# Second-layer matmuls ahead of the transposes in each turn of the expert tile pipeline

**Profiler page.** How to read it: one execution, slowest core, us unless ns; L and a number is a source line. 1 busy time by engine, 2 the same in 40 slices (tenths; PEclk the granted TensorE clock), 3 DMA queues, 4 the chain that set the end, 5 groups by cost and what they waited for, 6 DMA issues and landing times.

```text
span 778.9 us, 12441 instructions
## 1 busy us (share of the span) xinstructions
PE 643.6 (83%) x3556; PEld 372.4 (48%) x3556; DVE 563.0 (72%) x1214; ACT 482.6 (62%) x808; POOL 244.6 (31%) x368
## 2 busy tenths in 40 slices
PE   4302896997889999999989899999999958967991
PEld 4301785886643323333359423333333847756881
DVE  6700675697569999999935699999999247744872
ACT  4100654454569989999932589999999135533650
POOL 3473243244203535211101014521111013573441
PEclk9999999899989999999999699999999979988996
DMA  9999210200489311110044812211100500131313
GB/s 222 214 273 337 69 37 19 63 28 14 161 252 134 105 55 55 50 46 15 1 157 168 351 55 75 80 63 55 47 9 22 166 4 17 40 100 43 90 35 82
DMA packets 57408, 74.17 MB, mean 95 GB/s; under 512 B 5707, under 2 KB 42708, under 8 KB 56576
## 3 DMA queue, kind: packets, MB, share of 16 engines
q1 hardware_dynamic: 52352, 64.93, 29.7%
q0 software_dynamic: 4992, 8.45, 3.6%
HBM read 45.21 MB, written 29.96 MB: 97 GB/s over the span
## 4 chain that ended last, share of the span: by engine, by line
PE 67%; DVE 10%; DMA 7%; issue 6%; ACT 3%; DVEq 2%; SPq 2%; POOL 1%; POOLq 0%; ACTq 0%
PE ps L619 29%; PE ps L607 10%; PE ps L526 8%; PE ps L514 5%; DMA slots<-blank 4%; PE ps L640 4%; DVE pre L1047 3%; DVEq L1039 2%; PE ps L504 2%; PE ps L505 2%; PE ps L506 2%; DVE ef L1121 2%; ACT gel L746 1%; DMA xs<-slots 1%; DVE xt L1003 1%
## 5 line engine op out<-in xcount | busy, mean ns | idle before, releaser
L1121 DVE TENSOR_SCALAR_CACHE_REDUCE ef<-ps 128x1024 f32<-128x1024 f32 x256 | 306.9, 1214 | 13.3 <-PE ps L607 7.5
L804 ACT ACTIVATE ef<-ef,nmax 128x1024 f32<-128x1024 f32 x256 | 294.0, 1149 | 25.4 <-DVE ef L1121 19.3
L619 PE MATMUL ps<-ef,vs 128*64 128x512 f32 x1024 | 251.4, 612 | 1.4 <-issue 0.8
L1047 DVE TENSOR_TENSOR pre<-ps,b1bc 128x512 f32<-128x512 f32 x92 | 99.6, 1084 | 57.2 <-PE ps L506 36.1
L1283 POOL DMA_INDIRECT picked<-ysb,xs x92 | 90.0, 978 | 160.8 <-DVE ysb L1060 156.1
L1308 POOL TENSOR_TENSOR vs<-V,rsum 128x128 f32<-128x128 f32 x128 | 51.0, 399 | 270.5 <-DVE rsum L1127 270.5
L619 PEld LDWEIGHTS ps<-ef,vs 128*64 128x64 f32 x1024 | 63.6, 137 | 124.9 <-issue 111.5
L607 PE MATMUL ps<-qs,ks 64*128 64x512 f32 x512 | 100.9, 455 | 6.2 <-DVE ef L1121 5.7
L753 ACT ACTIVATE hts<-ps 128x512 f32<-128x512 f32 x92 | 54.8, 596 | 74.9 <-PE ps L514 74.8
L526 PE MATMUL ps<-e,hts 128*128 x736 | 100.9, 282 | 0.0
L607 PEld LDWEIGHTS ps<-qs,ks 64*128 64x128 f32 x512 | 41.2, 189 | 111.1 <-DVE ef L1121 102.2
(11 more groups left out here) (117 smaller groups left out, 592.4 us busy)
## 6 DMA issues: line engine op xcount, KB each, us to landing
qs<-qk_parts SPq DMA_DIRECT2D x32, 256.0 KB
ks<-qk_parts SPq DMA_DIRECT2D x32, 256.0 KB
slots<-blank SPq DMA_DIRECT2D x4, 1483.5 KB, 23.2
xs<-slots SPq DMA_DIRECT2D x20, 258.0 KB, 6.0
b1bc<-in_b SPq DMA_DIRECT2D x2, 2048.0 KB, 20.8
e<-in_w SPq DMA_DIRECT2D x2, 2048.0 KB, 23.9
yl<-picked SPq DMA_DIRECT2D x8, 512.0 KB, 5.2
qk_parts<-sthi SPq DMA_DIRECT2D x16, 256.0 KB, 3.7
```

Source lines behind the costliest of these rows:

```text
L619: last = nc.tensor.matmul(bank(6 + half)[x * VD:(x + 1) * VD, :], vs[:, t % VRING, x * VD:(x + 1) * VD], ef[:, (2 * t + x) % ERING, half * ...
L804: nc.scalar.activation(ef[:, c, :], ef[:, c, :], ACT.Exp, scale=-1.0, bias=nmax[:, c:c + 1], accum_out=esum[:, c:c + 1]).then_inc(s_exp, 1)
L1047: nc.vector.tensor_tensor(pre[f][:, J % 2, :].rearrange("q (c p) -> q c p", c=MC), bank(J % 2).rearrange("q (c p) -> q c p", c=MC), bias.r ...
L1121: nc.vector.tensor_scalar(ef[:, c, :], bank(slot_bank(u), 2), -1.0, None, ALU.mult, ALU.min, accum_out=nmax[:, c:c + 1]).then_inc(s_max, 1)
```

**Timings so far.**

- time, median of 3: 782.6 us
- the profiled execution: 780.77 us
- its span: 778.9 us
- PE busy (matmuls): 643.6 us, 83%
- DVE busy: 563.0 us, 72%
- ACT busy: 482.6 us, 62%
- GpSimd busy: 244.6 us, 31%
- share of the chain that ended last: PE 67%, DVE 10%, DMA 7%, issue 6%, ACT 3%

**Reference program.**

```python
def _L0_attn_ref(x, query_proj, key_proj, value_proj, output_proj):
    q = jnp.einsum('bnd,hkd->bnhk', x, query_proj)   # 16 heads of 16
    k = jnp.einsum('bnd,hkd->bnhk', x, key_proj)
    v = jnp.einsum('bnd,hvd->bnhv', x, value_proj)   # 16 heads of 64
    sim = jnp.einsum('bnkh,bmhk->bnhm', q, k)
    attn = softmax(sim * 1/sqrt(16), axis=1)
    o = jnp.einsum('bnhm,bmhv->bnhv', attn, v)
    return jnp.einsum('bnhv,dhv->bnd', o, output_proj)

def _L0_ffn_ref(x, Wr, br, W1, b1, W2, b2):          # M, E, K = 512, 8, 2
    flat = x.reshape(-1, h)
    probs = softmax(flat @ Wr + br)
    vals, idx = jax.lax.top_k(probs, K)
    w = vals / (sum(vals) + EPS)
    for e in range(E):
        we = jnp.sum(w * (idx == e), axis=-1)
        hmid = jax.nn.gelu(flat @ W1[e] + b1[e], approximate=False)
        y = hmid @ W2[e] + b2[e]
        out_acc = out_acc + we[:, None] * y
        weight_acc = weight_acc + we
    return out_acc / (weight_acc + EPS)

x = x + 0.5 * _L0_ffn_ref(_layernorm(x), ...)
x = x + _L0_attn_ref(_layernorm(x), ...)
x = x + 0.5 * _L0_ffn_ref(_layernorm(x), ...)
```

**Change tried.** In each turn PE issues the second layer of tile J-2 before the transposes of tile J-1. The waits of each function stay with it, and the order of work on the other engines stays.

```diff
                         if tt == 1 and Q + 1 < 2 * (f + 1) * QUADS:
                             turn(Q + 1)
                         beside(J)
-                    if first + 1 <= J <= first + STAGE:
-                        middle(J - 1)
                     if J == first + 2:
                         pe.wait_ge(s_e2[f], 16)
                     if J >= first + 2:
                         output(J - 2)
+                    if first + 1 <= J <= first + STAGE:
+                        middle(J - 1)
```

**Estimate beforehand.** PE was taken to set the expert stages' pace, newly waiting for the hts copy: 4 to 6 us over some 19 quads, up to 0.8 us per stage end, about 1 us back, sum +5 us; 787.6 us, range 783.5 to 791.0.

**Outcome.** Run time went up by 0.62%.

The changed kernel takes 787.41 us (median of 26 runs, 781.34 to 789.1) against 782.24 us for the kernel before, run beside it (26 runs, 777.77 to 784.64). The ratio is 1.0062, 95% interval 1.0045 to 1.0078: 4.9 us slower (0.0062 x 782.2).

A forecast was written before the change was run, and what follows sets the result against it.

The forecast's parts named there:

- the wait for gelu ahead of the transposes would go: Expert-stage turns: the change gives gelu 0.8 us more room, so PE's wait for it before the transposes should vanish.
- a loop of transposes, copy and second layer: Turns without a quad: about 0.64 + 0.60 + 0.15 + 0.81 = 2.20 us per turn, a delay of 0.15 to 0.2 us.
- the term: Last part of the 2.20 us turn without a quad: 0.81 us for the second layer.
- a turn with a quad's transposes would not grow: Turns with a quad: its own transposes cover the copy to hts, so the turn stays at 2.47 us.
- the 4 to 6 us forecast: Expert stages: total loss from delayed turns over some 19 quads that count, 4 to 6 us.
- The loss of four turns: Four turns with one quad: 9.07 us against 8.72, +0.35 us at most; about 0.2 us where DVE stretches turns.
- the 1 us forecast: Stretches where DVE is late: they give back about 1 us.
- the strongest way to the other side: Late gelus, mostly second stage beside routing, cost more than shown and vanish: about 779 us; chance of faster 0.10.
- nothing covers the last copies: Each stage's end: nothing covers the last copy to hts, adding up to 0.8 us.

**Why the prediction was right, and which of its sizes were not.**

**The cause.** The forecast was 787.6 us; the kernel takes 787.41 us against 782.24 us before, ratio 1.0062 (1.0045 to 1.0078). The main cause of the loss is a wait of PE for ACT's copy of the transposes (tile hts), once in every turn of the expert stages that runs evenly and has no transposes of a quad in it; such a turn is called steady here, and 42 of the 92 are. In the old order another tile's second layer and the next first layer lay between the transposes and the second layer that reads their copy; in the new order only the first layer does, which is shorter than the copy with its ways to and from ACT: PE would be at the second layer 1.13 us after the start of the transposes (measured with the second layer a tile further behind), and the copied tile is there for it after 0.64 + 0.60 + 0.12 = 1.36 us. Transposes, copy, second layer and the next transposes form a loop of one turn, and each steady turn takes 2.33 us instead of 2.14 us on average (2.03 and 2.18 us in turn, a few up to 2.62). With half of the copy left out, the copy fell by 0.21 us and so did these turns, to 2.12 us; the ratio to the kernel before went from 1.0062 to 0.9948 (0.9927 to 0.9968). The same cut in the old order left the turns as they were (ratio 0.9982, 0.9966 to 0.9998). With the new order kept but the second layer a tile further behind, the wait was gone and the turns took 2.03 us; that kernel is level with the one before (1.0005, 0.9985 to 1.0024), since it lost elsewhere what it won there: the three turns around the layer norm's transposes took 20.27 us instead of 13.29, with longer waits and a granted clock down to 0.50.

**Gelu gets room, and its wait goes.** This step, that the wait for gelu ahead of the transposes would go, was right. The old order lost 0.15 us in every second steady turn to a late gelu, and 0.2 to 0.6 us in eight others, where DVE's bias came late; the weight loader's idle time ahead of the transposes fell from 28.4 to 3.4 us.

**The length of the new loop.** The forecast closed a loop of transposes, copy and second layer, which would set the turn. The mechanism was right and the size too small: 2.20 us was forecast, 2.33 us measured. The sum was 0.64 us from transposes to copy, 0.60 us copy, 0.15 us to the second layer, 0.81 us second layer. The first three hold (0.64, 0.60, and 153.64 - 153.52 = 0.12 us). The last one failed: 0.81 us is the distance from the second layer to a first layer, as the old order has it, while the loop has transposes behind the second layer. That distance is 149.95 - 149.06 = 0.89 us without a wait and 152.28 - 151.32 = 0.96 us behind one: 0.15 us more than the term. Three such turns and one with a quad therefore take 3 x 2.33 + 2.47 = 9.46 us where 9.07 us was forecast, and 0.74 us more than the 8.72 us before, not 0.35 us at most.

Behind a wait the weights are not loaded ahead: the loads start 0.03 to 0.04 us before the matmul instead of 0.1 us or more, and this difference of 0.07 us is that between 0.89 and 0.96 us. The Trainium skill, "TensorE: Matmul & The Clock Gate", in "Step-by-step: what each phase is for", says that PE pulls weight loads ahead of matmuls in flight while matmuls stay in program order. The traces agree: the loads run ahead wherever their input is there (0.23 us where the second layer was a tile further behind) and stand where the copy is late.

**The quad's turn covers the copy.** The step that a turn with a quad's transposes would not grow was right: 2.47 us in both kernels, since four more transposes lie between.

**The sum.** That the total came out within 0.2 us is luck: two errors met. The steady turns lose more than the 4 to 6 us forecast: 8.3 us between the traces, and 9.1 us with the new order in the steady turns and at the last stage's end alone (ratio 1.0117, 1.0076 to 1.0157). The loss of four turns was taken at 0.2 to 0.35 us instead of the 0.44 to 0.68 us that the three steady stretches show on average, and over 19 quads instead of the 15 that lie in steady stretches. The rest gives back more than the 1 us forecast: 1.9 us between the traces. With the new order in the other turns alone the kernel was 1.4 us under the one before (0.9982, 0.9958 to 1.0006), so that this gain is likely but not settled by the times. With 8.3 us lost in the steady turns and up to 1.5 us at the ends of the stages, the 4.9 us of the medians leave some 5 us given back; where the part beyond 1.9 us lies stays open. This gain, late gelus made harmless, was named as the strongest way to the other side; it exists, as three turns of the second stage show, in which the routing of tokens holds DVE up (together 12.94 us or more in the old order, 10.0 us in the new one), and it is smaller than the loss.

**The end of a stage.** The step that nothing covers the last copies was right and its size a little small: two waits of 0.76 us for them, and +1.04 us from the last first layer to the end of the span, where up to 0.8 us was forecast.

**What to carry to other kernels.**

In a software pipeline over several engines, count for each hand-over what the issuing engine has between producing a tile and using what another engine makes of it. A reordering that gives one hand-over more room takes it from another: here gelu gained about 0.8 us, of which most steady turns needed 0.15 us or nothing, and the copy lost about as much, after which each such turn took 0.3 us longer than without any wait (2.33 instead of 2.03 us). When a time for a sequence is taken from rows, take it between the two operations that will be neighbours, and add what is lost when weights can't be loaded ahead. Lengthening the pipeline by a tile takes such a wait away, but everything that hangs on the tile's result (here the scatter, behind it GpSimd's rstd and the layer norm's transposes) comes a turn later too, and that cost as much as was won, in part through a lower granted clock after the longer waits.

**What the runs showed of the hardware.**

- ACT's copy from PSUM took 598 ns for 512 columns and 384 ns for 256, so 0.84 ns per column and about 170 ns fixed. The Trainium skill, "ScalarE: Activation LUTs", in "What ACT_TABLE_LOAD costs", has 186 ns and 0.833 ns per element for an activation with immediate scale and bias; the slope agrees and the fixed part measured here is some 16 ns less. Two copies of half the size would, by an estimate from the 384 ns, take 0.77 us one after the other.
- From the end of the copy to the first weight load that reads it 0.09 us pass (153.52 to 153.61), and in the half copy 0.10 us (150.60 to 150.70). Against a copy of 0.60 us this is not small: it is a third of the 0.3 us that a turn lost.
- The turns of stretches that are held up differ by 5 us between executions of the same order: the first 23 turns of the second stage take 75.20 us in the trace of the kernel before and 80.34 us in that of the kernel with the new order in the steady turns alone, which has the old order there. A loss in steady turns can be read from one trace; a gain in held-up ones needs many runs. The steady turns repeat within some 0.03 us.
- The granted clock fell after waits of PE, and not after each: in the kernel with the second layer a tile further behind it was 0.57 after a wait of 4.91 us, and in the kernel before it stayed at 1.00 after one of 2.39 us and was 0.64 after a further one of 1.91 us.
